# Attention scores on two row halves of the array, one ring of turned rows, and a new order of the attention batch

### What does this kernel compute?

```python
q = rope(split_heads(layernorm(x) @ Wq));  k = rope(split_heads(layernorm(x) @ Wk));  v = split_heads(layernorm(x) @ Wv)
w = softmax(q @ k.T * inv_sqrt_d + attention_mask)          # "own" path
a_k = split_heads(adapter @ Wk);  a_v = split_heads(adapter @ Wv)
a = tanh(gate) * softmax(q @ a_k.T * inv_sqrt_d)            # "adapter" path
x = x + (w @ v + a @ a_v) @ Wo
x = x + moe(layernorm(x))                                   # top 2 of 8 experts
```

### Which lines change?

- `qz` and `kk` become one ring `qkk` of five slots; a slot holds the turned queries, keys and adapter keys of eight heads (four pairs). `stack_out` copies queries, keys and adapter keys with one activation; no zero halves are kept.
- Every score matmul takes one head's 64 rows, partitions 0 to 63 (even heads) or 64 to 127 (odd heads). A transposed round holds eight heads of one path in both banks `st`, the even heads in one and the odd in the other, and alternates between the halves; so does the addition of the maxima, whose parts are laid out on 64 rows each. The scores for the maxima go in fours of one half, in the order of `HALVES`.
- VectorE no longer multiplies the reciprocals by the gate; POOL multiplies the adapter part by it before it adds the two parts.
- The loop over batches is written out, and the order of each engine's step is new; the projection of the queries moves to the end of the step before.

```diff
-        with eng.Fori(0, (NB - 8) // LOOP) as it:
-            for k in range(LOOP):
-                near(Batch(it, 4 + k, LOOP), ())
...
+        for n in range(NB):
+            b = Batch(0, n)
+            near(b, [d for d in (-2, -1, 1, 2) if not 0 <= n + d < NB])
...
+    def place_of(n, o):
+        k = OCTETS * n.n + o
+        return k % RING, Batch(0, (k - RING) // OCTETS), (k - RING) % OCTETS
...
         def paths_added(n, o):
+            gate = tg_r[:, o, :, :].rearrange("p r j -> p (r j)").unsqueeze(2).to_broadcast([P, 8, HD])
             pool.wait_ge(n_o2.sem, n_o2.at(n, o + 1))
...
+            pool.tensor_tensor(part2[:, 1, :, :], part2[:, 1, :, :], gate, ALU.mult).then_inc(n_rg.sem, 1)
+            pool.wait_ge(n_rg.sem, n_rg.at(n, o + 1))
...
         def stack_out(n, g):
-            act.wait_ge(t_pe.sem, t_pe.at(n.shift(-1), 2 * g + 2))
+            slot, past, octet = place_of(n, g // 2)
+            act.wait_ge(t_pe.sem, t_pe.at(past, 4 * octet + 4))
             act.wait_ge(stk_t.sem, stk_t.at(n, g + 1))
-            bank, pairs = half(ma[g % 2]), slice(2 * g, 2 * g + 2)
-            for j in range(2):
-                r = slice(64 * j, 64 * j + 64)
-                act.activation(qz[r, pairs, j, :], bank[r, 0:2], ACT.Copy)
-            keys = bank[:, 2:6].rearrange("p (k a) n -> p k a n", k=2)
-            act.activation(kk[:, :, pairs, :], keys, ACT.Copy).then_inc(stk_o.sem, 1)
+            turned = half(ma[g % 2])[:, 0:6].rearrange("p (k a) n -> p k a n", k=3)
+            j = 2 * (g % 2)
+            act.activation(qkk[:, slot, :, j:j + 2, :], turned, ACT.Copy).then_inc(stk_o.sem, 1)
...
+        def half_scores(n, o, k):
+            path, r = HALVES[k]
+            slot, rows = place_of(n, o)[0], slice(64 * r, 64 * r + 64)
+            pe.wait_ge(stk_o.sem, stk_o.at(n, 2 * o + 2))
+            pe.wait_ge(s_max[r].sem, s_max[r].at(n, 2 * o + k // 2))
...
             for j in range(4):
-                h = 4 * g + j
-                i = pe.matmul(sm[1][:, j, :], qz[:, h // 2, h % 2, :], akst[:, h // 2, :], start=True, stop=True)
+                i = pe.matmul(sm[r][:, j, :], qkk[rows, slot, 0, j, :], qkk[rows, slot, 1 + path, j, :],
+                              start=True, stop=True)
...
+        def scores_T(n, w):
+            o, path = w // 2, w % 2
...
+                pe.wait_ge(p_ex.sem, p_ex.at(n, 2 * w))
             if path == 0:
-                for part in range(2):
-                    pe.matmul(bank[:, :, :], mskp[:, n.par, part, :],
+                for r in range(2):
+                    for part in range(2):
+                        pe.matmul(st[r][:, :, :], mskp[:, n.par, part, :],
...
             for j in range(4):
-                h = 4 * g + j
-                i = pe.matmul(bank[:, j, :], hsel[:, h:h + 1].to_broadcast([3 * NH, P]), mT[:, path, :],
-                              start=False, stop=(j == 3), skip_group_check=True)
-            i.then_inc(t_pe.sem, 1)
+                for r in range(2):
+                    rows = slice(64 * r, 64 * r + 64)
+                    pe.matmul(st[r][:, j, :], qkk[rows, slot, 1 + path, j, :], qkk[rows, slot, 0, j, :],
+                              start=(path == 1 and j == 0), stop=False, skip_group_check=True)
+            for j in range(4):
+                for r in range(2):
+                    rows, p = slice(64 * r, 64 * r + 64), 4 * o + j
+                    i = pe.matmul(st[r][:, j, :], hsel[rows, p:p + 1].to_broadcast([64, P]), mT[rows, path, :],
+                                  start=False, stop=(j == 3), skip_group_check=True)
+                    if j == 3:
+                        i.then_inc(t_pe.sem, 1)
```

More of the change, by code:

```diff
@@ L40 @@
 VC = 32
-LOOP = 8
 LB = 4
@@ L45 @@
 TERMS = ((0, 0), (0, 1), (1, 0))
-STACK_AT = (6, 7, 8, 9, 10, 11, 13, 15)
-SCORES_AT = (8, 9, 10, 11, 12, 13, 14)
-BACK_AT = (7, 10, 14)
+OCTETS = NH // 8
+RING = 5
+HALVES = ((0, 0), (1, 1), (1, 0), (0, 1))
 class Batch:
@@ L150, in attention_phase @@
     aks = sb("aks", [P, NH, 4, HD], F16)
-    qz = sb("qz", [P, PAIRS, 2, P], F16)
-    kk = sb("kk", [P, 2, PAIRS, P], F16)
-    kst, akst = kk[:, 0], kk[:, 1]
+    qkk = sb("qkk", [P, RING, 3, 4, P], F16)
     vv = sb("vv", [P, 2, 2, NH, VW], F32)
[L155 to L158, removed]
+    mx = sb("mx", [P, 4, PAIRS], F32)
+    mr = sb("mr", [P, 4, PAIRS], F32)
+    mp = sb("mp", [P, 2, P], BF16)
+    mT = sb("mT", [P, 2, P], BF16)
     pr = sb("pr", [P, 2, 4, P], F32)
@@ L304, in load_m @@
             sp.wait_ge(m_lo.sem, m_lo.at(n.shift(-2)))
-            sp.wait_ge(s_own.sem, s_own.at(n.shift(-2)))
+            for bank_read in s_max:
+                sp.wait_ge(bank_read.sem, bank_read.at(n.shift(-2)))
             sp.dma_start(msk[:, n.par, :], source).then_inc(m_in.sem(n), 16)
@@ L383, in _ @@
         const(pool.memset(hsel[:, :], 0.0))
-        for part in range(3):
+        for k in range(6):
             const(pool.affine_select(out=hsel[:, :], in_=hsel[:, :], compare_op=ALU.not_equal, fill=1.0,
-                                     base=-NH * part, pattern=[[-1, NH]], channel_multiplier=1))
+                                     base=-(64 * (k // 3) + PAIRS * (k % 3)), pattern=[[-1, PAIRS]],
+                                     channel_multiplier=1))
+        const(pool.memset(mp[:, :, :], 0.0))
         const(pool.iota(posi[:, 0:NE], pattern=[[1, NE]], base=0, channel_multiplier=0))
@@ L448, in paths_added @@
         def paths_added(n, o):
+            gate = tg_r[:, o, :, :].rearrange("p r j -> p (r j)").unsqueeze(2).to_broadcast([P, 8, HD])
             pool.wait_ge(n_o2.sem, n_o2.at(n, o + 1))
+            if whole(n) and o == 0:
+                pool.wait_ge(act_c.sem, 1)
+            pool.tensor_tensor(part2[:, 1, :, :], part2[:, 1, :, :], gate, ALU.mult).then_inc(n_rg.sem, 1)
+            pool.wait_ge(n_rg.sem, n_rg.at(n, o + 1))
             if o == 0:
@@ L454, in paths_added @@
                 pool.wait_ge(o_lo.sem, o_lo.at(n.shift(-1)))
-            pool.tensor_tensor(heads(on)[:, 8 * o:8 * o + 8, :], part2[:, 0, :, :], part2[:, 1, :, :],
-                               ALU.add).then_inc(n_o.sem, 1)
+            pool.tensor_tensor(heads(on)[:, 8 * o:8 * o + 8, :].rearrange("p (j r) d -> p r j d", r=2),
+                               part2[:, 0, :, :].rearrange("p (r j) d -> p r j d", r=2),
+                               part2[:, 1, :, :].rearrange("p (r j) d -> p r j d", r=2), ALU.add).then_inc(n_o.sem, 1)
         def w_slice(n):
@@ L618, in step @@
                 out_hi(d)
[L619 to L643, removed]
+            if n:
+                q_high(n)
+            exps(b, 0)
+            exps(b, 1)
+            if d:
+                out_T(d)
+            if n:
+                k_high(n)
+                ak_high(n)
+            exps(b, 2)
+            exps(b, 3)
+            if c:
+                router_exp(c)
+            w_slice(b)
+            values_T(b, 0)
+            exps(b, 4)
+            if n:
+                stack_out(n, 0)
+            exps(b, 5)
+            if n:
+                stack_out(n, 1)
+            if d:
+                h_high(d)
+            exps(b, 6)
+            if n:
+                stack_out(n, 2)
+            if d:
+                h_transposed(d)
+            exps(b, 7)
+            if n:
+                stack_out(n, 3)
+            exps(b, 8)
+            values_T(b, 1)
+            exps(b, 9)
+            if n:
+                stack_out(n, 4)
+            exps(b, 10)
+            if n:
+                stack_out(n, 5)
+            exps(b, 11)
+            if m:
+                x_high(m)
+            exps(b, 12)
+            if n:
+                stack_out(n, 6)
+            values_T(b, 2)
+            exps(b, 13)
+            if n:
+                stack_out(n, 7)
+            exps(b, 14)
+            exps(b, 15)
             if n:
                 own_values(n)
-            values_T(b, 3)
             if m:
                 x_turned(m)
+            values_T(b, 3)
             if n:
@@ L762, in rotate_k, with maxima @@
             rotate(n, 2, ma[1], t3, k_p, k_t1, k_t2, free)
[L764 to L772, removed]
+        def maxima(n, t):
+            for k in range(2 * (t % 2), 2 * (t % 2) + 2):
+                (path, r), o = HALVES[k], t // 2
+                dve.wait_ge(s_pe[r].sem, s_pe[r].at(n, 2 * o + k // 2 + 1))
+                if path == 0:
+                    dve.tensor_tensor(sm[r][:, :, :], sm[r][:, :, :],
+                                      msk[:, n.par, :].unsqueeze(1).to_broadcast([P, 4, P]),
+                                      ALU.add).then_inc(s_mask.sem, 1)
+                    dve.wait_ge(s_mask.sem, s_mask.at(n, 2 * o + r + 1))
+                dve.tensor_reduce(mx[:, 2 * path + r, 4 * o:4 * o + 4], sm[r][:, :, :], AX.X,
+                                  ALU.max).then_inc(s_max[r].sem, 1)
         def neg_max(n, b=None):
-            dve.wait_ge(s_own.sem, s_own.at(n))
```

(201 more changed lines are left out.)

52 lines of the change are left out of this document (19 added, 33 removed).

### What did one profiled run look like?

The page is one execution under the profiler, slowest core; times in us unless marked ns, Lnnn a source line. Parts: engine busy times, 40 slices in busy tenths (PEclk is TensorE's granted clock), DMA queues, the critical chain, the costliest instruction groups (busy, mean ns, idle before and its releaser), DMA issues. The chain is left out here.

```text
span 2122.7 us, 54435 instructions
## 1 busy us (share of the span) xinstructions
PE 1896.9 (89%) x18697; PEld 1172.2 (55%) x18698; DVE 1423.5 (67%) x3493; ACT 1219.1 (57%) x2228; POOL 721.2 (34%) x795
## 2 busy tenths in 40 slices
PE   4898899999998999999899999999983799999997
PEld 2555555555555555555555555555551566666664
DVE  5567788888887878888787888888865333333332
ACT  4566666666665666666566666666662434344342
POOL 3223233322322223333232332233322344444443
PEclk8999999999999999999999999999996899999999
DMA  3011111111111111111111111111012444444443
GB/s 124 24 34 34 34 34 35 40 45 51 35 35 35 35 34 35 34 34 39 32 38 57 40 34 35 34 35 34 29 47 71 96 83 86 79 86 82 82 86 60
DMA packets 64040, 106.15 MB, mean 50 GB/s; under 512 B 19088, under 2 KB 23184, under 8 KB 63312
## 3 DMA queue, kind: packets, MB, share of 16 engines
q0 software_dynamic: 18144, 37.31, 9.7%
q1 hardware_dynamic: 45680, 65.96, 9.4%
HBM read 67.51 MB, written 35.72 MB: 49 GB/s over the span
## 5 line engine op out<-in xcount | busy, mean ns | idle before, releaser
L574 ACT ACTIVATE pr<-st 128x512 f32<-128x512 f32 x512 | 300.0, 592 | 170.9 <-PE st L1159 170.8
L455 POOL TENSOR_TENSOR on<-part 128x128 f32<-128x128 f32 x128 | 74.4, 581 | 658.8 <-DVE part L805 650.9
L1506 PE MATMUL y<-w1s,hgT 128*128 x1704 | 280.0, 314 | 4.9 <-ACT hgT L1420 4.9
L767 DVE TENSOR_REDUCE mx<-md 128x4 f32<-128x512 f32 x256 | 176.3, 689 | 95.7 <-PE md L1115 81.2
L1173 PE MATMUL av<-pr,vv 128*17 128x128 f32 x4096 | 211.9, 279 | 11.6 <-ACT pr L574 11.6
L1506 PEld LDWEIGHTS y<-w1s,hgT 128*128 128x128 f16 x1704 | 164.4, 98 | 96.6 <-issue 5.3
L1150 PE MATMUL st<-qz,kk 128*128 128x256 f16 x1024 | 198.7, 276 | 6.5 <-DVE mT L793 6.5
L566 ACT ACTIVATE qz<-ma 64x256 f16<-64x256 f16 x512 | 191.6, 374 | 19.1 <-PE ma L1091 16.2
L1159 PE MATMUL st<-mT,hsel 96*128 96x128 bf16 x2048 | 202.1, 221 | 0.0
L772 DVE TENSOR_REDUCE mx<-md 128x4 f32<-128x512 f32 x256 | 176.9, 691 | 8.7
L1154 PE MATMUL st<-identr,mskp 128*128 128x512 f32 x512 | 182.7, 438 | 0.0
(11 more groups left out here) (210 smaller groups left out, 3965.2 us busy)
## 6 DMA issues: line engine op xcount, KB each, us to landing
wst<-in_w SPq DMA_DIRECT2D x32, 352.0 KB, 3.1
cin<-in_ctx SPq DMA_DIRECT2D x32, 256.0 KB, 3.7
xin<-in_x SPq DMA_DIRECT2D x32, 256.0 KB, 3.4
xres<-in_x SPq DMA_DIRECT2D x32, 256.0 KB, 3.4
out<-x SPq DMA_DIRECT2D x32, 256.0 KB, 2.1
h_pairs<-ohs SPq DMA_DIRECT2D x32, 256.0 KB, 2.1
msk<-in_mask SPq DMA_DIRECT2D x32, 64.0 KB, 3.3
lrow<-lists SPq DMA_DIRECT2D x71, 1.0 KB, 3.5
```

The lines of the kernel that those rows point to most:

```text
L574: act.activation(pr[:, path, :, :], st[path][:, :, :], ACT.Exp).then_inc(p_ex.sem, 1)
L767: dve.tensor_reduce(mx[:, 1, 4 * g:4 * g + 4], sm[1][:, :, :], AX.X, ALU.max).then_inc(s_ad.sem, 1)
L1506: i = pe.matmul(y1[s.par][j][:, 0:F], hgT[:, s.par, a, c, :], w, start=(n == 0), stop=(n == 11))
```

### How fast was the old version?

| what | before |
|---|---|
| median of 3 runs | 2124.62 us (2122.55 to 2127.8) |
| profiled execution, its own time | 2124.53 us |
| its span in the profile | 2122.7 us |
| TensorE busy in the span | 1896.9 us (89%) |
| VectorE busy | 1423.5 us (67%) |
| ScalarE busy | 1219.1 us (57%) |
| POOL busy | 721.2 us (34%) |
| mean granted TensorE clock | 0.975 |

### What did the forecast say?

The prediction took TensorE's streamed columns to bound the attention batches, with VectorE close behind. It counted 115 us of TensorE work saved, less some 15 us of new waits, and expected about 2025 us, range 1970 to 2090.

### What happened to the run time?

The kernel now needs 4.8% more time.

The changed kernel takes 2228.66 us (median of 8 runs, 2221.05 to 2232.53) where the kernel before takes 2126.76 us in the same series: a ratio of 1.0475, 95% interval 1.0459 to 1.0491. It is 102 us slower. The span of the profiled execution grew from 2122.7 to 2227.6 us.

A forecast was written before the change was run, and what follows sets the result against it.

The forecast's parts named there:

- I take off some 15 us: Whole run: deduction for VectorE standing nearly level with TensorE and both transposed banks waiting for two exponentials of 0.59 us.
- TensorE's columns set the pace, with VectorE close behind: Attention batches: TensorE busy 276.9 of 300 us, VectorE 247.1; about 3.6 and 8 us idle per 47 us batch.
- Two row halves at the same time: Transposed rounds: even and odd heads on two 64-row halves run together, halving about 7.2 us a batch to 3.6.
- 115 us in all: TensorE's transposed scores and maxima, sixteen rounds a batch: 3.6 us a batch saved over 32 attention batches.
- The strongest way to a slower time: Halves don't overlap, columns cost the same, tighter pairing adds 1 us of waits a batch: about 2155 us; slower 0.09.
- Neither lies on the path: ScalarE's single stack copy (perhaps 0.85 us) and POOL's gate (four of about 0.6 us) only make room.

### Why was the prediction wrong?

The prediction was 2025 us, range 1970 to 2090, with 0.88 for faster; 2228.66 us were measured, and the sign is wrong.

- **The main cause of the measured slowdown is the new order of calls, in one stretch of the batch.** From the first stack of turned rows to the first scores for the row maxima the changed kernel takes 8.56 us where the kernel before took 4.61. In the new order the value matmuls come up against exponentials that stand behind copies in ScalarE's order, and TensorE reaches the router and the scores late. With nothing but the order in that stretch rewritten, on ScalarE and TensorE together, the kernel took 2134.43 us, 94 us less, level with the kernel before (ratio 1.0015). The wait of the value matmuls, mostly for exponentials, went from 11.6 to 79.2 us with the change, and to 16.6 us with the order mended.
- **The step that failed: "I take off some 15 us" for the waits given back.** The sum was 115 us of TensorE's work saved, less 15 us of new waits. Measured, its work fell by 45 us and its waits grew by 149. The prediction named waits of the right kind, VectorE's work level with TensorE's and the two exponentials with little between, and priced them at a tenth of what came. It summed busy time and did not lay the new order of calls out for one batch: which call on ScalarE stands between two exponentials, and what VectorE must have done before a stack can start.
- **"TensorE's columns set the pace, with VectorE close behind" held for the kernel before and not beyond it.** With the choice of the two experts moved out of VectorE's first half, and TensorE untouched, the kernel before gained only 21 us (ratio 0.9900). The changed kernel with its order mended gained 88 us by the same move and took 2045.93 us (ratio 0.9598). So VectorE's chain from the rotation of the queries to the stacks was what TensorE waited for there. In the changed kernel TensorE waits 46 us more for the selection and some 32 us more for the context's low part than before. Fewer columns on TensorE bring it to these waits sooner, but the change also put the calls that wait earlier in TensorE's order, and the choice and the context's low part later in VectorE's, behind the rotations; how the waits divide between the two was not tested. The wait for the context's low part, 35.6 us, is still there in the fastest kernel.
- **Two row halves at the same time: right.** Eight matmuls of 128 columns on alternate halves take 0.22 to 0.24 us, as four whole ones did. The strongest way to a slower time that the prediction named, halves that don't overlap and 2155 us, is refuted by this; the kernel became slower by another way.
- **"115 us in all": too large.** TensorE's busy time fell by 45 us with the change and by 65 us with the order mended. The prediction halved 0.45 us of scores and maxima in each of the sixteen rounds. An adapter round gave that: for eight heads 0.90 us (two of 0.45) became 0.46. An own round, which has mask matmuls as well, gave less: two of 0.93 us (821.30 to 822.23 us in the timeline of the kernel before) became one of 1.57, 0.29 us less. Eight heads go from 2.76 to 2.03 us, 2.9 us a batch or 93 us. What takes part of the 93 us back is probably the change between half rows and the whole array. It adds about 0.1 us: with the order mended, the next whole-array matmul starts 0.32 us after eight half-row ones began (816.89 to 817.21), and 0.22 us where another half-row matmul follows (822.44 to 822.66). Counting the switches to and from the narrow value matmuls too, the batch has 46 changes of shape where it had 32; 14 more at 0.1 us each are an estimate of 45 us, which no run isolates. The Trainium skill has a rule for it (TensorEngine Tiling (Array Packing), Key Properties: a change of the tiling mode drains the engine), and the trace agrees with 0.1 us.
- **"Neither lies on the path", of the one copy and the gate: right for the gate, not for the copy.** The gate put back on VectorE gave 2235.68 us, 1.0491 times the kernel before of its series, beside 1.0475 with the gate on POOL: no measurable difference. The copy has the length that was forecast (0.815 us, 0.85 forecast), but its place in ScalarE's order, between two exponentials, is part of the stretch that cost 94 us.

Shown by runs: the order of the middle stretch costs 94 us; moving VectorE's choice of experts gives 88 us once that is mended, and 21 us in the kernel before; the gate is off the path of the changed kernel. From the trace alone: the size of what the row halves saved. With the halves taken one after the other the kernel took 2286.4 us, 58 us more than the changed kernel, but its granted clock was 0.939 instead of 0.965, so that the 58 us are not the halves' alone.

### What carries over to other kernels?

A saving on the busiest engine is worth at most the slack of the next chain: before counting it, lay out one period of the new order, call by call, and look for what stands between two operations that the busiest engine waits for. A change of the work and a change of the order are two changes: measure each by itself where they can be taken apart. In an engine's queue, a copy put between two exponentials holds up the second, and whatever waits for both; here they started 2.7 us apart, and 1.4 us with the order mended. When a saved microsecond doesn't appear in the time, the idle column ahead of each group tells which chain took it, and moving one block of that chain to where its engine waits shows whether it did.

### What did the runs show of the hardware?

Waits of about the same sum, grouped otherwise, went with a lower granted clock and a loss of time. The changed kernel has waits of 1.42, 0.66 and 1.27 us in the stretch from 803 to 812 us at a clock of 1.00. Where the list places were moved as well, a wait of 0.94 us stood ahead of the first stack and one of 2.05 us that began 2.8 us after it; the clock was 0.70 over the 5.3 us that followed, part of it at the lower of its two levels (1.2 and 2.4 GHz). TensorE's busy time rose by 43 us for the same instructions, and the kernel took 51 us more than without that move. That the grouping is the reason is not shown by a run of its own.

VectorE's small operations can take long beside POOL. In the changed kernel the choice of the experts has an operation on 8 values per partition that takes 2.19 us while POOL runs its low part of the keys (793.97 to 796.10 us); the same operation takes 0.22 us where it was moved to. Timeline of VectorE and of POOL in the changed kernel, then of VectorE with the choice moved:

```profile
793.95 2.19 DVE L879 TENSOR_SCALAR key<-lg,top 128x8 f32<-128x8 f32 x1
```

```profile
793.97 2.13 POOL L422 TENSOR_TENSOR ks<-t,ks 128x1024 f16<-128x1024 f32 x1
```

```profile
797.37 0.22 DVE L877 TENSOR_SCALAR key<-lg,top 128x8 f32<-128x8 f32 x1
```

The whole choice, from its first operation to its last, is 6.1 us long there (792.95 to 799.09) and 2.9 us here (796.88 to 799.78). In the changed kernel each of its three long operations ends within 0.04 us of the end of a POOL operation: 794.03 beside 794.01, 796.14 beside 796.10, 798.89 beside 798.87. The Trainium skill states a rule for this (SBUF — State Buffer, Who interferes with whom: VectorE in one of its two-port modes, which tensor_scalar can enter, and GpSimd contend for a shared pair of ports; whoever issues first has it for its whole instruction, and the other blocks). The trace agrees that one waits out the other's instruction, with 2.19 us beside 0.22; which mode the operation was in, and which of the two issued first, it does not show.
